# Writing out the experts' loop on every engine, and moving the back-transpose to the end of its step

## The edit

The four turns of the loop become Python loops at build time, so each engine's program holds all 32 expert steps in a row, with constants in place of register values. In layer 1, the back product becomes the last of its step's list.

```diff
-        1: [("back", b - 1, 3), ("hid", b, 2), ("hid", b, 3)],
-        2: [("oT", b - 1, 0), ("oT", b - 1, 1), ("hid", b, 4), ("hid", b, 5)],
-        3: [("out", b - 1, 0), ("hid", b, 6), ("hid", b, 7)],
-        4: [("back", b, 0), ("turn", b, 2, 0), ("turn", b, 2, 1), ("out", b - 1, 1), ("xT", b + 1, 0), ("xT", b + 1, 1)],
+        1: [("hid", b, 2), ("hid", b, 3), ("back", b - 1, 3)],
+        2: [("hid", b, 4), ("hid", b, 5), ("oT", b - 1, 0), ("oT", b - 1, 1)],
+        3: [("hid", b, 6), ("hid", b, 7), ("out", b - 1, 0)],
+        4: [("turn", b, 2, 0), ("turn", b, 2, 1), ("out", b - 1, 1), ("xT", b + 1, 0), ("xT", b + 1, 1), ("back", b, 0)],
         5: [("qk", b + 1, 0), ("qk", b + 1, 1)],
         6: [("qk", b + 1, 2), ("qk", b + 1, 3)],
-        7: [("back", b, 1), ("turn", b, 3, 0), ("turn", b, 3, 1), ("v", b + 1, 0)],
+        7: [("turn", b, 3, 0), ("turn", b, 3, 1), ("v", b + 1, 0), ("back", b, 1)],
         8: [("v", b + 1, 1)],
         9: [("y", b, 0)],
-        10: [("back", b, 2), ("y", b, 1)],
+        10: [("y", b, 1), ("back", b, 2)],
...
     if b == B - 1:
         rows[5], rows[6], rows[9], rows[10] = [("y", b, 0)], [("y", b, 1)], [], [("back", b, 2)]
-        rows[7], rows[8] = rows[7][:-1] + [("peak", b, 0)], [("peak", b, 1)]
+        rows[7], rows[8] = rows[7] + [("peak", b, 0)], [("peak", b, 1)]
...
@@ SyncE
-            iteration(EXPERTS_AT, True)
-            with sp.Fori(EXPERTS_AT + 1, SHARED_AT) as i:
+            for i in range(EXPERTS_AT, SHARED_AT):
                 iteration(i, True)
@@ GpSimd
-            chain.loop(EXPERTS_AT, SHARED_AT, PER, lambda i: iteration(i, experts=True))
+            for i in range(EXPERTS_AT, SHARED_AT):
+                iteration(i, experts=True)
@@ ScalarE
-            with act.Fori(EXPERTS_AT, SHARED_AT) as i:
+            for i in range(EXPERTS_AT, SHARED_AT):
                 iteration(i, experts=True)
@@ VectorE
-            chain.loop(EXPERTS_AT, SHARED_AT, 3 * PER, lambda i: iteration(i, experts=True))
+            for i in range(EXPERTS_AT, SHARED_AT):
+                iteration(i, experts=True)
@@ TensorE
-            with pe.Fori(EXPERTS_AT, SHARED_AT) as i:
+            for i in range(EXPERTS_AT, SHARED_AT):
                 iteration(i, experts=True)
```

## The computation

```
# layer 0
xn = layernorm(x)
q, k, v = heads(xn @ Wq), heads(xn @ Wk), heads(xn @ Wv)     # 16 heads of 128
att = softmax(causal(rope(q) @ rope(k).T / sqrt(128))) @ v
moe: scores = softmax(xn @ gate_w.T); the 6 best of 64 experts per token,
     at most 64 tokens per expert, (silu(g) * u) @ down of width 96, weighted sum;
     plus one shared expert of width 192
x = x + att @ Wo + moe(xn)
# layer 1
xn = layernorm(x)
q, k, v = split(xn @ w_qkv)                                   # 16 heads of 16
q, k = layernorm(rope(q)) * scale + bias, the same for k
a = tril((q @ k.T) ** 4);  att = (a / a.sum(-1)) @ v
y = gelu(xn @ tern(W1).T + b1) @ tern(W2).T + b2              # ternary weights
x = x + att @ w_out + quantise_4bit(y)                        # one scale for all of y
```

## Where the time went without the edit

| | |
|---|---|
| time, median of 3 runs | 1411.75 us (1397.32 to 1414.88) |
| the profiled execution's own time | 1409.66 us |
| its span in the trace | 1408.0 us |
| mean granted TensorE clock | 0.922 |
| busy: TensorE matmul, weight load | 1225.6 us (87%), 916.5 us (65%) |
| busy: VectorE, ScalarE, GpSimd | 906.6 us (64%), 662.0 us (47%), 706.9 us (50%) |
| instructions | 22375 |

### One profiled run, no edit

How to read it: one execution, slowest core, us unless ns; L and a number is a source line. 1 busy time by engine, 2 the same in 40 slices (tenths; PEclk the granted TensorE clock), 3 DMA queues, 4 the chain that set the end, 5 groups by cost and what they waited for, 6 DMA issues and landing times. The chain is left out here.

```text
span 1408.0 us, 22375 instructions
## 1 busy us (share of the span) xinstructions
PE 1225.6 (87%) x7632; PEld 916.5 (65%) x7632; DVE 906.6 (64%) x1517; ACT 662.0 (47%) x1391; POOL 706.9 (50%) x704
## 2 busy tenths in 40 slices
PE   3958869999999999999999989899975879787885
PEld 2836657777877777777777767666753555555552
DVE  5488955664664655556788876767656755647354
ACT  2432324544544445445444445566525647384552
POOL 1335854544544544545566657767833516243334
PEclk9888879999999999999999999999997879889796
DMA  7000021211221131121122113222310000000001
GB/s 243 1 1 1 2 59 53 100 65 54 82 69 49 36 115 53 48 99 36 34 84 89 37 28 67 31 38 59 41 22 0 1 0 1 1 1 1 0 2 60
DMA packets 27838, 62.17 MB, mean 44 GB/s; under 512 B 5601, under 2 KB 12258, under 8 KB 27362
## 3 DMA queue, kind: packets, MB, share of 16 engines
q1 hardware_dynamic: 18690, 38.58, 8.1%
q0 software_dynamic: 7760, 21.11, 7.0%
q10 hardware_dynamic: 1296, 1.36, 0.3%
HBM read 52.64 MB, written 8.39 MB: 43 GB/s over the span
## 5 line engine op out<-in xcount | busy, mean ns | idle before, releaser
L519 POOL TENSOR_SCALAR pr<-pr,rl 128x128 f32<-128x128 f32 (+3 forms) x256 | 221.2, 876 | 2.3 <-DVE rl L984 1.6
L655 ACT ACTIVATE pr<-ps,nmax 128x128 f32<-128x128 f32 (+3 forms) x256 | 131.9, 524 | 153.4 <-DVE nmax L969 139.1
L512 POOL TENSOR_TENSOR qs<-qs,rope_q 128x512 f32<-128x512 f32 x64 | 83.1, 1298 | 228.9 <-ACT qs L668 228.9
L1464 PE MATMUL ps<-kr,qr 128*128 128x128 f32 (+3 forms) x512 | 179.0, 473 | 0.0
L1521 PE MATMUL ps<-pT,vt 128*128 128x512 f32 (+3 forms) x512 | 157.0, 449 | 13.9 <-DVE pT L1012 12.0
L1521 PEld LDWEIGHTS ps<-pT,vt 128*128 128x128 f32 x512 | 97.4, 197 | 72.1 <-issue 36.2
L581 POOL TENSOR_SCALAR_AFFINE_SELECT sq<-sq 128x512 f32<-128x512 f32 (+1 forms) x48 | 51.3, 1068 | 176.6 <-ACT sq L723 176.6
L969 DVE TENSOR_REDUCE nmax<-ps 128x1 f32<-128x128 f32 (+3 forms) x256 | 114.6, 486 | 39.0 <-PE ps L1465 34.2
L1450 PE MATMUL ps<-wo,ctxT 128*128 128x256 f32 x512 | 129.3, 398 | 10.8 <-DVE acc L947 10.1
L979 DVE TENSOR_TENSOR qr<-ps,rope_q 128x512 f32<-128x512 f32 x64 | 44.1, 690 | 134.3 <-PE ps L1312 53.7
L688 ACT COPY ctxT<-ps 128x512 f32<-128x512 f32 x64 | 37.4, 585 | 195.3 <-PE ps L1521 195.3
(11 more groups left out here) (226 smaller groups left out, 3011.5 us busy)
## 6 DMA issues: line engine op xcount, KB each, us to landing
wgu<-in_wgu SPq DMA_DIRECT2D x32, 384.0 KB, 3.3
wraw<-in_wqkv SPq DMA_DIRECT2D x9, 768.0 KB, 4.5
wdn<-in_wdn SPq DMA_DIRECT2D x32, 192.0 KB, 3.3
expert_rows<-eo POOLq DMA_DIRECT2D x32, 128.0 KB, 3.0
acc<-in_x SPq DMA_DIRECT2D x4, 512.0 KB, 5.9
xn_rows<-xn SPq DMA_DIRECT2D x4, 512.0 KB, 3.4
wo<-in_wo SPq DMA_DIRECT2D x8, 256.0 KB, 2.6
grow<-expert_rows,slot POOLq DMA_INDIRECT x96, 3.7
```

Of the source, the lines that this page charges most:

```text
L512: nc.gpsimd.tensor_tensor(t[:], t[:], table[:, 1, :], ALU.mult).then_inc(crossed, 1)
L519: nc.gpsimd.tensor_scalar(row, row, rl[:, qb:qb + 1], 1.0, ALU.mult, ALU.mult).then_inc(norm_rdy, 1)
L655: nc.scalar.activation(pr[(j - 1) % 2][:, c:c + n], ps[:, 3 * 512 + c:3 * 512 + c + n], ACT.Exp, bias=nmax[:, qb:qb + 1], accum_out=lsum[: ...
L1464: mm(ps[:, 3 * 512 + c:3 * 512 + c + n], qr[:, qb * P:(qb + 1) * P], kr[:, 0:n], start=True, stop=False)
```

## Forecast, written ahead of the run

TensorE was taken to set the pace in the experts' loop and to wait on ScalarE and late banks in layer 1; 1411.75 - 13 - 12 = 1387 us, with 1369 to 1405 us 8 times in 10.

## Timing with the edit

New time over old: 0.9856, so faster.

The changed kernel takes 1383.45 us in the median, the kernel before beside it 1406.31 us; the ratio is 0.9856 (95% interval 0.9813 to 0.99), a gain of 20 us (14 to 26). The profiled executions span 1408.0 and 1377.2 us, 30.8 us apart: one is near the slow end of its kernel's times (1397.32 to 1414.88 us), the other at the fast end (1378.85 to 1388.0 us), so what this pair shows adds up to more than the timed gain. I cut each span at the first and last of TensorE's gate and up products (the experts' steps) and at the first transpose of `xnb`, the normalised input of layer 1.

What follows compares the result with a forecast made beforehand.

Steps and rivals of the forecast that it cites:

- In the experts' loop TensorE sets the pace, and ScalarE stands about 4.8 us at each jump back, passed on to TensorE: Experts' loop: TensorE busy 422.32 of 430 us; three ScalarE gaps of about 4.8 us cause 6.7 us of waits, lower clock.
- 13 of these 16 us: Experts' loop written out: 13 us gained, from a bound of 7.7 us TensorE idle time plus 8.6 us of clock.
- TensorE waits 23.7 us for the copied attention sums because ScalarE is still emptying the products of the step before: Layer 1, old order: eleven TensorE waits, 23.7 us in all, laid on ScalarE still emptying the previous step's products.
- With the back product last, the hidden, turn and v products fill that wait, and their evictions start earlier: Layer 1, new order: other products fill the 23.7 us wait and are evicted earlier; no separate size given.
- VectorE's divide comes last, so its next fourth power comes later, above all after step 7: Layer 1, cost of the new order: later fourth power and attention product, worst after step 7; no separate size given.
- A good third of 31.8 us, 12 us: Layer 1, new order: 12 us gained, clock included, of 23.7 us waits for attention sums and 8.1 us for banks.
- The sum: Whole kernel: 1411.75 us less 13 us for the loop and 12 us for layer 1 gives 1387 us.
- The way to the other side: Straight code stalls on fetches, late divide costs two us in 16 groups: 1437 us; slower by over 2% given 0.04.

## Review

### Why the prediction was right, and where its steps missed

The time was forecast at 1387 us and came out at 1383.45 us. The forecast gain was 25 us, from 1411.75 us; the measured one is 20 us (14 to 26), against 1406.31 us for the kernel before, whose median a fourth execution had lowered (ratio 0.9856, 0.9813 to 0.99). The main cause is that ScalarE's loop is gone: with that one loop written out and everything else as before, the stretch of the experts' steps fell from 458.5 to 440.2 us; with all loops but ScalarE's written out it was 452.0 us, with all five loops kept 458.5 and 451.3 us. The second, smaller cause is that in layer 1 the back product now stands behind the v product (step 7) and the y product (step 10).

- "In the experts' loop TensorE sets the pace, and ScalarE stands about 4.8 us at each jump back, passed on to TensorE": right, and shown. ScalarE's next instruction came 2.4 to 2.6 us after its jump and the one behind it 3.0 to 3.5 us later; on TensorE, VectorE and GpSimd the next one came in about 0.3 us. TensorE waited 2.2 us behind each, 6.7 us in all, and over 320 to 330 us, behind the first, its granted clock was 0.73; over 442 to 452 and 560 to 570 us, behind the others, it was 0.66 and 0.68. Three short jumps of ScalarE put into the straight code cost nothing (440.5 us). The Trainium skill says in "Runtime: NRT & Kernel Launch", section "Instruction fetch mechanics", that a taken branch to code outside the current window of two pages must fetch the page before execution goes on. ScalarE's trace agrees: three instruction fetches of 8 KB behind a long jump, and no stall at a short one. The same section of the Trainium skill gives most engines an instruction memory of 512 instructions, which would hold a turn of 268; ScalarE fetched again at each jump back all the same, and there the measurement decides.
- "13 of these 16 us" for the loop, that is, TensorE's idle time of 7.7 us and 2% of clock, 8.6 us, less some 3 us: the two terms were right and the discount was not needed. With the jump gone no other wait stepped in, and TensorE was busy 440.46 of 440.50 us. The profiled pair gave 18.0 us in this stretch, but against the other two executions that keep ScalarE's loop (451.3 and 452.0 us) it is 11 us, since the lower clock lasts longer or shorter behind about the same idle time. Timed alone, the written-out loops are worth 17 us (11 to 22), which holds the 13.
- "TensorE waits 23.7 us for the copied attention sums because ScalarE is still emptying the products of the step before": true of the shorter waits, in steps 1 and 4 (0.9 to 1.9 us each), where ScalarE's activations on the hidden products come ahead of the copy. The three longest waits, 4.8 us each in step 10 and 14.4 of the 23.7 us, had another reason: ScalarE's program has the deviation of the heads ahead of the copy, and that waited 5.12 us for VectorE's variances. This is where the change gained most, 16.7 us over four sequences, because the y products fill that wait at the full clock (1.00, against 0.52 over the 7 us from 1219 us on before). So the gain there came by a path that the prediction had wrong. Copying the attention sums ahead of the deviation, the other way to end this wait, was not run.
- "With the back product last, the hidden, turn and v products fill that wait, and their evictions start earlier": right for v (step 7, 11.6 us less, though step 8 gives 7.1 us back), wrong for the hidden products. Step 1 won 7.5 us and steps 2 and 3 lost 13.0 us, as ScalarE's activations set the pace there. In steps 2 and 3 it is not the back product that moved but the `oT` and `out` products of the attention output. With steps 1 to 4 put back and only steps 7 and 10 changed, layer 1 took 349.5 us against 355.0 us, and the kernel 1375.01 us (ratio 0.978, 0.9746 to 0.9813).
- "VectorE's divide comes last, so its next fourth power comes later, above all after step 7": right. TensorE's waits for it rose from 7, 12.2 us, to 16, 20.6 us, and one of 2.41 us stands right behind step 7.
- "A good third of 31.8 us, 12 us" for the new order in layer 1: too high as timed. Alone it was worth 5 us (0.4 to 10). In the profiled pair layer 1 went from 366.3 to 355.0 us, but a run of the new order alone took 358.9 us there, and the old order 362.0 to 368.7 us.
- The sum: the loops brought about 4 us more than was counted and the order about 7 us less, and the kernel before, with one more execution, had a median 5 us under the 1411.75 us from which the forecast started. That the time fits within 4 us is in part luck.
- The way to the other side, straight code that stalls for its fetches, did not come: in all five kernels with ScalarE's code written out the experts' stretch was 440.2 to 440.6 us.

What stays open is why ScalarE alone pays: VectorE jumps back over 316 instructions, more than ScalarE's 268, TensorE over 1454, and both went on in 0.3 us. No run changed the length of a loop.

### What to carry to other kernels

Look at each engine's gap behind its own loop jump; here ScalarE stood 4.6 to 5.1 us and the others went on in 0.3 us, and writing out that one engine's loop can bring all that writing out five brings, as it did here. A wait that TensorE has in one step is worth filling only if the engine that feeds the next steps has room: where it sets the pace, the work moved forward just waits one step later, so move products only in steps where it has room. Count a wait of TensorE at more than its length: here 7 to 8 us of idle time in the experts' steps, most of it in three waits of 2.2 us, went with 11 to 18 us, the rest being the lower clock behind them.

### What the runs showed of the hardware that was not expected

- A jump of ScalarE back over 268 instructions left it standing 4.2 to 5.1 us (nine jumps in three executions); after one over a single semaphore increment the next instruction came in 0.16 to 0.18 us; after jumps over 144, 316 and 1454 instructions GpSimd, VectorE and TensorE went on in about 0.3 us.
- Behind a long jump of ScalarE three blocks of 8 KB came over the instruction queue within 7 us, and ScalarE's late instructions came 1.5 to 1.9 us behind the start of one; in straight code its blocks came 29 to 70 us apart, and no gap without a cause was seen.
- The same 7.2 to 7.7 us of TensorE's idle time in the experts' stretch went with 451.3, 452.0 and 458.5 us of length: the rest is the time at the lower granted clock (a mean of 0.99, 0.99 and 0.98), which the idle gaps start but whose length they do not fix.
